# h's rescale moved from VectorE to GpSimd in a fused retention and FP4 feed-forward block

## What was changed

The scales of h and the product of h's grid with them leave VectorE and become GpSimd work, for all tiles but the last, whose product stays on VectorE. The scales now lie in SBUF instead of a PSUM bank. In GpSimd's order the scales follow the division of h; the product stands ahead of `z_sum` in the first and the last step, and behind it in the others, where `x_low_part` moves behind both. ScalarE's copy of tile 1 moves to the end of its step, and TensorE waits for the product by name.

```diff
@@ GpSimd
+            def h_size(t):
+
+                pool.wait_ge(h_peak, t + 1)
+                if later(t):
+                    pool.wait_ge(h_quant, t)
+                pool.tensor_scalar(h_scale[:], h_max[:], 1.0 / 6.0, 1e-12, ALU.mult, ALU.max).then_inc(h_scaled, 1)
+
+            def h_rescale(t):
+
+                pool.wait_ge(h_gridded, t + 1)
+                pool.wait_ge(h_scaled, t + 1)
+                if later(t):
+                    pool.wait_ge(h1_turned, t)
+                pool.tensor_tensor(blocks(hq[:, 0:F]), blocks(h_grid[:]), spread(h_scale[:]), ALU.mult).then_inc(h_quant, 1)
...
@@ first_step of GpSimd
                 h_divide(0)
+                h_size(0)
                 rope_sum(1)
...
                 y_gains(0)
+                h_rescale(0)
                 x_low_part(3)
                 shift(3)
                 z_sum(0)
@@ second_step of GpSimd
                 h_divide(1)
+                h_size(1)
...
                 y_gains(1)
+                z_sum(1)
+                h_rescale(1)
                 x_low_part(4)
-                z_sum(1)
                 gate_gain(2)
@@ step of GpSimd
                 h_divide(i - 1)
+                h_size(i - 1)
...
                 y_gains(i - 1)
                 if exists(i + 2):
-                    x_low_part(i + 2)
-                if exists(i + 2):
                     shift(i + 2)
                 z_sum(i - 1)
+                h_rescale(i - 1)
+                if exists(i + 2):
+                    x_low_part(i + 2)
                 gate_gain(i)
@@ finish of GpSimd
                 h_divide(LAST - 1)
+                h_size(LAST - 1)
...
                 y_gains(LAST - 1)
-                size_last()
+                h_rescale(LAST - 1)
+                h_size(LAST)
                 z_sum(LAST - 1)
@@ VectorE: the same two operations leave every step
             def h_largest(t):
 
                 dve.wait_ge(h1_mul, t + 1)
+                if later(t):
+                    dve.wait_ge(h_scaled, t)
...
-                h_size(i - 1)
-                h_rescale(i - 1)
@@ second_step of ScalarE
                 copy_keys(2)
-                h_again(1)
                 x_magnitude(3)
                 gate_and_values(2)
                 normalise(4)
+                h_again(1)
@@ TensorE, turn_h
                 if kept(t):
                     pe.wait_ge(masked0, min(t + 2, TILES - 1))
+                    pe.wait_ge(h_quant, t + 1)
```

More of the change, by code:

```diff
@@ L191, in block_kernel @@
         h_quot = sb("h_quot", [P, F])
-        h_scale_last = sb("h_scale_last", [P, F // BLOCK])
+        h_scale = sb("h_scale", [P, F // BLOCK])
         h_grid = sb("h_grid", [P, F], F16)
@@ L218, in block_kernel @@
         h_magic_home = banks[:, 5:7, P:P + half_f]
-        h_scale = bank[turned_bank][:, G * HD:G * HD + F // BLOCK]
         x_magic_home = {0: bank[turned_bank][:, D:2 * D], 1: x_magic_first[:]}
@@ L705, in step @@
                 if exists(i + 2):
-                    x_low_part(i + 2)
-                if exists(i + 2):
                     shift(i + 2)
                 z_sum(i - 1)
+                h_rescale(i - 1)
+                if exists(i + 2):
+                    x_low_part(i + 2)
                 gate_gain(i)
-            def size_last():
-                pool.wait_ge(h_peak, TILES)
-                pool.tensor_scalar(h_scale_last[:], h_max[:], 1.0 / 6.0, 1e-12, ALU.mult, ALU.max).then_inc(h_scaled, 1)
             def variance_last():
@@ L881, in h_inverse @@
                 dve.tensor_scalar(h_inv[:], h_rec[:], SIX, 1e12, ALU.mult, ALU.min).then_inc(h_inverted, 1)
-            def h_size(t):
-                dve.wait_ge(h_abs, t + 1)
-                dve.tensor_scalar(h_scale, h_max[:], 1.0 / 6.0, 1e-12, ALU.mult, ALU.max).then_inc(h_scaled, 1)
             def h_difference(t):
@@ L898, in h_to_grid @@
                                          ALU.subtract).then_inc(h_gridded, 1)
[L900 to L904, removed]
             def y_variance(t):
@@ L1022, in first_step @@
                 h_to_grid(0)
-                h_size(0)
                 y_variance(0)
-                h_rescale(0)
                 keep_state(0)
@@ L1048, in second_step @@
                 rope_cosines(2)
-                h_size(1)
                 x_inverse(3)
@@ L1053, in second_step @@
                 y_variance(1)
-                h_rescale(1)
                 h_products(2)
@@ L1113, in h_rescale_last @@
                 dve.wait_ge(h_scaled, TILES)
-                dve.tensor_tensor(blocks(hq[:, 0:F]), blocks(h_grid[:]), spread(h_scale_last[:]), ALU.mult).then_inc(h_quant, 1)
+                dve.tensor_tensor(blocks(hq[:, 0:F]), blocks(h_grid[:]), spread(h_scale[:]), ALU.mult).then_inc(h_quant, 1)
             def y_gain_last():
@@ L1147, in finish @@
                 y_variance(LAST - 1)
-                h_size(LAST - 1)
-                h_rescale(LAST - 1)
                 keep_state(LAST - 1)
```

## The program it belongs to

```python
xn = layernorm(x)
# retention: Q, K (rotated and scaled), V, gate from xn; causal decay; per-head norm to Yn
attn = (silu(xn @ W_G) * Yn) @ W_O
# feed-forward, every operand in blockwise FP4 along the last dimension, 16 to a block
def fp4_quant_dequant(a):
    scale = max(max(abs(block)) / 6, 1e-12)
    return nearest_of_grid(block / scale) * scale
h = silu(fp4(xn) @ fp4(w_gate).T) * (fp4(xn) @ fp4(w_up).T)      # 704 columns
out = x + attn + fp4(h) @ fp4(w_down).T
```

## The kernel as it stood

| what | before |
|---|---|
| median of 3 runs | 141.15 us (141.1 to 141.21) |
| span of the profiled execution, slowest core | 139.3 us |
| its own runs, all three | 141.21, 141.15, 141.1 us |
| TensorE busy | 130.2 us (93%) |
| VectorE busy | 120.0 us (86%) |
| GpSimd busy | 94.5 us (68%) |
| ScalarE busy | 78.3 us (56%) |
| granted TensorE clock, die 0 and die 1 | 1.000, 1.000 |
| chain of waits by engine | TensorE 74%, VectorE 8%, GpSimd 6%, ScalarE 4% |

### One profiled run, no edit

One profiled execution on the slowest core, in us unless ns is written; L12 is line 12 of the kernel. 1 busy time (PEld: TensorE's weight loads), 2 busy tenths in 40 slices (PEclk: granted clock), 3 DMA queues, 4 the chain that ended last, 5 costly groups with the idle time before them and its releaser, 6 DMA issues.

```text
span 139.3 us, 3069 instructions; the slowest of 8 cores (138.8 to 139.3 us)
## 1 busy us (share of the span) xinstructions
PE 130.2 (93%) x1163; PEld 110.6 (79%) x1163; DVE 120.0 (86%) x258; ACT 78.3 (56%) x200; POOL 94.5 (68%) x113
## 2 busy tenths in 40 slices
PE   0999989999999999999999999999999999998791
PEld 0997569787788878889888988888888888886691
DVE  0399997899989969998998899889898988999971
ACT  4213899968568585828455755556353706256230
POOL 1568997779969986964975797389737754676500
PEclk9999999999999999999999999999999999999999
DMA  4999999994000000001000100010010001001001
GB/s 131 193 278 322 289 342 265 355 314 172 2 5 2 0 0 5 0 0 42 0 0 0 42 0 0 8 37 0 0 41 4 0 0 42 0 0 42 1 20 55
DMA packets 6030, 10.48 MB, mean 75 GB/s; under 512 B 640, under 2 KB 4352, under 8 KB 5888
## 3 DMA queue, kind: packets, MB, share of 16 engines
q1 hardware_dynamic: 5872, 10.23, 24.3%
q10 hardware_dynamic: 144, 0.07, 0.2%
HBM read 9.24 MB, written 1.05 MB: 74 GB/s over the span
## 4 chain that ended last, share of the span: by engine, by line
PE 74%; DVE 8%; POOL 6%; ACT 4%; issue 2%; DMA 2%; DVEq 0%
PE banks L1503 12%; PE banks L1505 12%; PE banks L1504 12%; PE banks L1509 6%; PE banks L1510 4%; PE banks L1594 4%; PE banks L1727 3%; PE banks L1611 2%; POOL raw L551 2%; PE banks L1579 2%; DMA ident<-const_ident_dram 2%; PE banks L1682 2%; PE banks L1738 2%; PE banks L1648 1%; PE banks L1653 1%
## 5 line engine op out<-in xcount | busy, mean ns | idle before, releaser
L1503 PE MATMUL banks<-w_gu_hi,xqT_hi 128*128 128x512 f32 (+1 forms) x48 | 18.9, 393 | 0.3 <-ACT yT L1253 0.3
L1505 PE MATMUL banks<-w_gu_hi,xqT_lo 128*128 128x512 f32 (+1 forms) x48 | 18.0, 375 | 0.0
L1504 PE MATMUL banks<-w_gu_lo,xqT_hi 128*128 128x512 f32 (+1 forms) x48 | 17.9, 372 | 0.0
L606 POOL TENSOR_TENSOR h_quot<-h,h_inv 128x704 f32<-128x704 f32 x7 | 9.8, 1393 | 11.8 <-DVE h_inv L881 11.7
L593 POOL TENSOR_TENSOR qk<-qk_cos,qk_sin 128x512 f32<-128x512 f32 x8 | 10.9, 1368 | 5.1 <-DVE qk_cos L853 5.1
L1503 PE MATMUL banks<-w_qkvg_hi,xT_hi 128*128 128x512 f32 x32 | 13.3, 415 | 0.0
L618 POOL TENSOR_TENSOR rstd<-var_eps,power 128x9 f32<-128x9 f32 x7 | 12.8, 1826 | 0.5
L1505 PE MATMUL banks<-w_qkvg_hi,xT_lo 128*128 128x512 f32 x32 | 12.6, 394 | 0.0
L1504 PE MATMUL banks<-w_qkvg_lo,xT_hi 128*128 128x512 f32 x32 | 12.5, 391 | 0.0
L1515 PE MATMUL banks<-ident 128*128 128x128 f32 x50 | 8.6, 357 | 3.7 <-DMA ident<-const_ident_dram 3.7
L1509 PE MATMUL banks<-w_dn_both,hT_hi 128*128 128x256 f32 x42 | 11.5, 297 | 0.0
(11 more groups left out here) (174 smaller groups left out, 412.4 us busy)
## 6 DMA issues: line engine op xcount, KB each, us to landing
waves<-const_waves_dram SPq DMA_DIRECT2D x1, 2304.0 KB, 15.0
x_in<-in_x_dram SPq DMA_DIRECT2D x8, 128.0 KB, 7.4
raw<-in_w_gu_dram SPq DMA_DIRECT2D x2, 512.0 KB, 7.8
xT_in<-in_xT_dram SPq DMA_DIRECT2D x8, 128.0 KB, 8.9
out_dram<-y_out SPq DMA_DIRECT2D x8, 128.0 KB, 2.1
waves<-const_waves_dram SPq DMA_DIRECT2D x2, 384.0 KB, 9.1
raw<-in_w_down_dram SPq DMA_DIRECT2D x2, 352.0 KB, 9.4
w_qkg<-in_w_qkg_dram SPq DMA_DIRECT2D x1, 512.0 KB, 8.2
```

The source lines that it names most:

```text
L606: pool.tensor_tensor(blocks(h_quot[:]), blocks(h[:]), spread(h_inv[:]), ALU.mult).then_inc(h_divided, 1)
L1503: pe.matmul(out, hi[:, k], w_hi[:, k], start=start, stop=False)
L1504: pe.matmul(out, hi[:, k], w_lo[:, k], start=False, stop=False)
L1505: return pe.matmul(out, lo[:, k], w_hi[:, k], start=False, stop=stop)
```

## Timing with the edit

New time over old: 1.0309, so slower.

The kernel became slower: 145.55 us (median of 4 runs, 145.25 to 145.85) against 141.12 us of the kernel before, a ratio of 1.0309 with an interval of 1.0294 to 1.0325. That is 4.4 us; 1.4 us were forecast.

A forecast was written before the change was run, and what follows sets the result against it. The prediction took TensorE to set the pace in the middle of the run, at about 13.2 us a step. It summed 141.15 + 1.3 (first step) + 0.1 (end) = 142.55 us, in the range 141.7 to 143.3.

The forecast's parts named there:

- VectorE's relief is worth nothing in the steady steps: Steady steps: about 1.08 us per tile leaves VectorE but becomes idle time, as h's products wait for ScalarE's silu.
- the product costs nothing there on GpSimd: Steady steps: GpSimd takes on about 1.4 us per tile; h comes at 87.25, before TensorE turned it at 87.95.
- z of tile 0 comes 1.4 us late and TensorE stands for 1.3 us: First step: product ahead of z's sum on GpSimd, z ends at 49.26, TensorE stands for about 1.3 us.
- TensorE can't make this up: After the first step: TensorE, being bound by itself later, keeps the whole loss of about 1.3 us.
- The step that failed: End of run: late h and ScalarE's copy delay the last tile's y, mostly hidden by VectorE's queue: 0.1 us.
- The rival: Tail starts 0.9 us earlier without the product, first-step stall is refilled: 140.3 us; chance of faster by over 0.2%: 0.08.

## Looking back

### Why the prediction was wrong

The direction was right and the size was not: 1.4 us forecast, 4.4 us measured, and 145.55 us lies outside 141.7 to 143.3 us.

**The main cause of the outcome** is the end of the run, not the steps in the middle: 3.0 of the 4.4 us arise there, 1.77 us of delay and 1.27 us of lost clock. h's product of the last but one tile comes from GpSimd at 126.56 us; ScalarE's copy of it stands in order ahead of the last tile's gate and values; TensorE waits 1.81 us for the values, and on three of the eight cores of the profiled execution the granted clock then falls to 0.50, which is 1.2 GHz. With only that order on ScalarE altered, the kernel went from a ratio of 1.0309 to one of 1.0122, about 2.6 of the 4.4 us. With the order kept and TensorE fed with idle transposes during the wait, no core's clock fell and the ratio was 1.0207: the clock is 1.2 us of it by the spans of the slowest core, 1.4 us by the ratios.

**That VectorE's relief is worth nothing in the steady steps** was right. The prediction said that VectorE's products of h, next in its order, wait for ScalarE's silu in any case; after the change they had 6.5 us of such waiting. With tiles 1 to 5 alone moved to GpSimd there was no gain (ratio 1.0010, 1.0000 to 1.0021), and a stretch of four steady steps took 53.07 us against 52.90.

**That the product costs nothing there on GpSimd** was right to 0.17 us, once: h of tile 1 is there at 62.80 us, and TensorE, which had begun to turn z at 62.60, turned h a little late. The size was right too: 1387 ns measured for the 1.4 us taken from the division.

**That z of tile 0 comes 1.4 us late and TensorE stands for 1.3 us** was right in mechanism, the product standing ahead of z's sum: TensorE waited 1.36 us, and z was turned 1.51 us later. That TensorE can't make this up was wrong for 0.31 us, which came back in the next stretch, in which the kernel before had a wait of 0.2 us for yT; so this step is worth 1.2 us. With tile 0 handled as before, scales in PSUM included, the two stretches took 24.90 us, against 24.93 us before.

**The step that failed is the last**: "That delays the last tile's y by some tenths, of which VectorE's own queue hides most: 0.1 us." The prediction had seen that GpSimd hands over h of the last but one tile late and that ScalarE's copy of it stands ahead of the gate and the values, and it put h at 125.3 on the old time scale. That was right: 126.56 less the 1.4 us that the steps before had cost. But it followed the values only to their use in y and not to the first instruction that waits for them, TensorE's scores, which overwrite the bank of gate and values. The end of the kernel before, core 7:

```profile
121.10 0.89 DVE L904 TENSOR_TENSOR hq<-h_grid,banks 128x704 f32<-128x704 f16 x1
...
122.67 0.28 ACT L1248 ACTIVATE hq<-hq 128x64 f32<-128x64 f32 x1
...
123.64 0.47 ACT L1213 ACTIVATE val<-banks,rstd 128x256 f32<-128x256 f32 x1
...
124.46 0.73 PE L1594 MATMUL banks<-qT,kT 32*128 32x128 f32 x16
```

The values were there at 124.11 and the scores began at 124.46: there were some tenths of slack and not two microseconds. The term was 0.1 us and measured 1.77 us. The alteration of ScalarE's order gave back 1.16 us of it; with the last but one tile's product back on VectorE instead, and ScalarE's order left as changed, all of the 1.77 us was gone.

**A term that was missing** is the clock. An idle TensorE of 1.8 us ahead of dense work cost three cores another 1.27 us, and a kernel on eight cores is timed by the slowest. The Trainium skill, "TensorE: Matmul & The Clock Gate", section "What's actually happening", says that activity is what releases the throttle; the run with idle transposes agrees, with all cores at 0.997 to 1.000 and the values no earlier.

**A second missing term** is what GpSimd's new work does to small operations of VectorE next to it: the inverse of h's scale, on 44 columns, took 0.78 us instead of 0.18 us while the product ran. In the changed kernel this adds nothing, as VectorE then waits another 0.8 us for the scores; with ScalarE's order altered it is what is left of the 1.77 us, 0.61 us, by the traces and not by a run that isolates it.

**The rival**, a faster kernel because the tail, a chain through VectorE, starts 0.9 us earlier, did not happen: VectorE's products of h of the last tile waited 1.06 us for the silu, and the stretch from z of the last but one tile to the end took 7.47 us against 7.48. Of the stall in the first step 0.31 us was made up, not all.

### What to carry to other kernels

When work moves to another engine its result comes later, so follow each consumer to the instructions that stand behind it in that consumer's order, and those to the first engine that waits for them, down to who reuses their buffer. Do it for the first and the last step by themselves, where orders differ from the steady one. A new idle gap on TensorE is to be priced with the clock it may cost on the slowest core (here 1.2 us behind a gap of 1.8 us). To undo a part of a change for a test means to put its data back where they lay, too: with the scales left in their new place the test gave back 0.5 us of a 1.5 us delay.

### What the runs showed of the hardware that was not expected

Behind a gap of 1.8 us on TensorE the granted clock fell on three of eight cores in the profiled execution (core 6: 0.58 and 0.50 in the two stretches behind it, where 1.00 is 2.4 GHz and 0.50 is 1.2 GHz), and the other five stayed at 1.00. In the three other executions five, six and four cores fell. With the gap filled by 16 transposes none fell in four executions. A gap of 1.36 us in the first step left the clock of core 6 at 1.00. Which cores fall changed from one execution to the next, and what decides it was not found.

A VectorE operation on 44 columns whose input and output lie in SBUF, the memory that the engines work from, took 0.78 to 0.80 us when GpSimd had a 1.39 us product under way, and ended with it; with its output in PSUM it took 0.20 us beside the same product. The Trainium skill, "SBUF — State Buffer", section "Who interferes with whom", states that VectorE's `tensor_scalar` can take the port pair that it shares with GpSimd, that the one that issues first holds it for the whole instruction, and that the other fully blocks. The two runs that differ in the scales' home alone agree: 0.80 us against 0.20 us, and by ratio 1.0108 (1.0086 to 1.0129) against 1.0056 (1.0037 to 1.0076) for the kernel.
